# One phase by chunks for the adding of experts, two norms, linear attention, the next norm and the logits

## What was changed

The three phases 9, 10 and 11 become one phase. The expert rows are fetched back in four pieces per buffer instead of two. The two nested norms become one scale, `(var * (1 + eps) + eps^2) ** -0.5`, by two GpSimd operations. ScalarE applies the learned scale and shift while it takes the transposed chunk out of PSUM, and makes the gates of all four chunks by Sigmoid before the exponentials of the first. `elu(q) + 1` is now `max(q + 1, exp(-relu(-q)))`, with two Relu and two Exp on ScalarE and one operation each for q and k on VectorE. The biases of v and of the output are added in PSUM by a matmul with one row of ones; ScalarE copies v out. The output is added into X directly, and the statistics, the norm, the transposing and the logits of each chunk follow within the loop over chunks.

```diff
@@ mx_sync: the fetch of the expert rows
+            for c in range(NCH):
                 for n in range(2):
+                    dst = (U[:, :, :], uT[:, :].rearrange("p (t d) -> p t d", d=D))[n][:, c * CT:(c + 1) * CT, :]
+                    r0 = (n * NT + c * CT) * P
+                    sp.dma_start(dst, y_rows[r0:r0 + CT * P, :].rearrange("(t p) d -> p t d", p=P))\
+                        .then_inc((s.gat0, s.gat1, s.gat2, s.gat3)[c], 16)
...
@@ la_* replace tr_dve, tr_pe, tr_act, tr_pool of n = 2 and 3 and the old la_pe, la_act, la_dve
+        LA_SUM, LA_RS, LA_LN, LA_T, LA_VAR, LA_X = 2 * NCH, 2 * NBATCH + 4, 2 * (NBATCH + NCH), 2 * NCH, 4, 2 * NBATCH + NCH
+        LB_T, LB_G, LB_Q, LB_K, LB_V, LB_A, LB_N, LB_X = (B[4], B[5]), (B[2], B[3]), B[0], B[1], B[3], (B[4], B[5]), (B[6], B[7]), B[2]
         def la_pe(pe, ph):
...
+            def v_proj(c):
                 if c:
                     pe.wait_ge(s.n_v, c)
+                else:
+                    pe.wait_ge(s.n_gate, NCH)
+                pe.matmul(LB_V[:, :].rearrange("p (t d) -> p t d", t=CT), ones[0:1, :],
+                          bc(lbv_row[0:1, :].unsqueeze(1), [1, CT, D]), start=True, stop=False, skip_group_check=True)
                 for j in range(CT):
+                    t = c * CT + j
+                    m = pe.matmul(LB_V[:, j * P:(j + 1) * P], uT[:, t * P:(t + 1) * P], nqkv[:, 2 * D:3 * D],
+                                  start=False, stop=True, skip_group_check=True)
+                m.then_inc(s.n_vps, 1)
...
+            def out_proj(c):
                 pe.wait_ge(s.n_oT, c + 1)
+                pe.matmul(LB_N[0][:, :].rearrange("p (t d) -> p t d", t=CT), ones[0:1, :],
+                          bc(lbp_row[0:1, :].unsqueeze(1), [1, CT, D]), start=True, stop=False, skip_group_check=True)
                 for j in range(CT):
+                    m = pe.matmul(LB_N[0][:, j * P:(j + 1) * P], noT[:, j * P:(j + 1) * P], nproj[:, :],
+                                  start=False, stop=True, skip_group_check=True)
+                m.then_inc(s.n_yps, 1)
...
+            turned(0)
+            turned(1)
+            gate_proj(0)
+            k_proj(0)
+            turned(2)
+            gate_proj(1)
+            q_proj(0)
+            turned(3)
+            gate_proj(2)
+            gate_proj(3)
+            v_proj(0)
+            for i in range(-1, NCH + 3):
+                if has(i - 1):
+                    out_proj(i - 1)
+                if has(i - 2):
+                    x_turned(i - 2)
+                if has(i):
+                    sums(i)
+                if has(i + 2):
+                    k_proj(i + 2)
+                if has(i + 1):
+                    if i >= 0:
+                        v_proj(i + 1)
+                    scores(i + 1)
+                if has(i + 2):
+                    q_proj(i + 2)
+                if has(i):
+                    o_turn(i)
+                if has(i - 3):
+                    logits(i - 3)
             phase_end(pe, "pe", ph)

         def la_act(act, ph):
+            def gates(c):
+                act.wait_ge(s.n_gps, c + 1)
+                act.activation(la_chunk(gate, c), LB_G[c % 2][:, :], ACT.Sigmoid, bias=vec[:, V_LGATE:V_LGATE + 1])\
+                    .then_inc(s.n_gate, 1)

+            def exps(c):
+                act.wait_ge(s.n_k, c + 1)
                 if c:
+                    act.wait_ge(s.n_kf, c)
+                    act.wait_ge(s.n_qf, c)
+                act.activation(z1[:, :], kf[c % 2][:, :], ACT.Relu, scale=-1.0).then_inc(s.n_neg, 1)
+                act.wait_ge(s.n_qps, c + 1)
+                act.activation(z0[:, :], LB_Q[:, :], ACT.Relu, bias=labias[:, 1:2], scale=-1.0).then_inc(s.n_neg, 1)
+                act.wait_ge(s.n_neg, 2 * c + 1)
+                act.activation(z1[:, :], z1[:, :], ACT.Exp, scale=-1.0).then_inc(s.n_exp, 1)
+                act.wait_ge(s.n_neg, 2 * c + 2)
+                act.activation(z0[:, :], z0[:, :], ACT.Exp, scale=-1.0).then_inc(s.n_exp, 1)
...
+            act.preload_act_table(ACT.Sigmoid)
+            normed(0)
+            for c in range(1, NCH):
+                normed(c)
+                gates(c - 1)
+            gates(NCH - 1)
+            act.preload_act_table(ACT.Exp)
+            act.wait_ge(s.n_bias, 2)
+            for i in range(-1, NCH + 2):
+                if has(i - 1):
+                    o_out(i - 1)
+                if has(i + 1):
+                    exps(i + 1)
+                    v_out(i + 1)
+                if has(i - 2):
+                    x_out(i - 2)
             phase_end(act, "act", ph)

         def la_dve(dve, ph):
+            def moments(c, k):
+                for t in range(c * CT, (c + 1) * CT):
+                    m = dve.bn_stats(st6[:, t, :], X[:, t, :])
+                m.then_inc(s.stats_raw, 1)
+                dve.wait_ge(s.stats_raw, LA_SUM + k * NCH + c + 1)
+                for t in range(c * CT, (c + 1) * CT):
+                    m = dve.bn_aggr(mv[:, t, :], st6[:, t, :])
+                m.then_inc(s.stats_ready, 1)
+            def normed(c, k):
+                dve.wait_ge(s.rs_ready, LA_RS + k * NCH + c + 1)
+                for t in range(c * CT, (c + 1) * CT):
+                    m = dve.tensor_scalar(U[:, t, :], X[:, t, :], mv[:, t, 0:1], rs[:, 1, t:t + 1],
+                                          ALU.subtract, ALU.mult)
+                m.then_inc(s.ln_done, 1)
+            def added(c):
+                add_experts(dve, 0, c)
+                dve.wait_ge(s.x_sum, 2 * (c + 1) * CT)
+                moments(c, 0)

+            def gated(c):
+                dve.wait_ge(s.n_gate, c + 1)
+                dve.wait_ge(s.n_kps, c + 1)
                 if c > 1:
                     dve.wait_ge(s.n_att, 2 * c - 2)
+                dve.scalar_tensor_tensor(kf[c % 2][:, :], LB_K[:, :], bk, la_chunk(gate, c), ALU.add, ALU.mult)\
+                    .then_inc(s.n_k, 1)

             def features(c):
                 dve.wait_ge(s.n_exp, 2 * c + 1)
+                dve.scalar_tensor_tensor(kf[c % 2][:, :], kf[c % 2][:, :], 1.0, z1[:, :], ALU.add, ALU.max)\
+                    .then_inc(s.n_kf, 1)
                 dve.wait_ge(s.n_exp, 2 * c + 2)
+                dve.scalar_tensor_tensor(qf[c % 2][:, :], LB_Q[:, :], labias[:, 0:1], z0[:, :], ALU.add, ALU.max)\
+                    .then_inc(s.n_qf, 1)
...
+            def result(c):
+                xc = X[:, c * CT:(c + 1) * CT, :]
                 dve.wait_ge(s.n_yps, c + 1)
+                dve.tensor_tensor(xc, LB_N[0][:, :].rearrange("p (t d) -> p t d", t=CT), xc, ALU.add)\
+                    .then_inc(s.x_new, 1)
+                dve.wait_ge(s.x_new, LA_X + c + 1)
+                moments(c, 1)
...
+            added(0)
+            for c in range(1, NCH):
+                added(c)
+                normed(c - 1, 0)
+            normed(NCH - 1, 0)
+            dve.wait_ge(s.n_bias, 2)
+            for i in range(-1, NCH + 1):
+                if has(i + 1):
+                    gated(i + 1)
+                if has(i):
+                    masked(i)
+                if has(i - 1):
+                    result(i - 1)
+                if has(i + 1):
+                    features(i + 1)
+                if has(i):
+                    divided(i)
+                if has(i - 1):
+                    normed(i - 1, 1)
             phase_end(dve, "dve", ph)

+        def la_pool(pool, ph):
+            for k in range(2):
+                a_, b_ = ((1.0 + LN_EPS, LN_EPS * LN_EPS), (1.0, LN_EPS))[k]
+                for c in range(NCH):
+                    ts = slice(c * CT, (c + 1) * CT)
+                    pool.wait_ge(s.stats_ready, LA_RS + k * NCH + c + 1)
+                    pool.tensor_scalar(rs[:, 0, ts], mv[:, ts, 1], a_, b_, ALU.mult, ALU.add).then_inc(s.rs_var, 1)
+                    pool.wait_ge(s.rs_var, LA_VAR + k * NCH + c + 1)
+                    pool.tensor_tensor(rs[:, 1, ts], rs[:, 0, ts], mhalf[:, 0:CT], ALU.pow).then_inc(s.rs_ready, 1)
...
@@ calls, on every engine the same
+            la_pool(pool, 9)
+            mx_pool(pool, 1, 10)
-            tr_pool(pool, 2, 9, vA_ones, twice=True)
-            nothing(pool, "pool", 10)
-            tr_pool(pool, 3, 11)
-            mx_pool(pool, 1, 12)
```

More of the change, by code:

```diff
@@ L291, in build @@
         we2 = cut(E * 2 * HR, E * HR)
-        xn = sb("xn", [P, CH])
+        gate = cut(3072, NT * P)
+        labias = sb("labias", [P, 2])
         qf = [flat(pA[0]), gl_flat[:, 0:CH]]
@@ L444, in build, with tr_dve @@
         HALF = NT // 2
[L445 to L451, removed]
+        TR_RS = (0, NBATCH + 2)
+        TR_LN = (0, NBATCH + NCH)
+        def tr_dve(dve, n, coef, ph):
+            adds = n
+            first_x = NBATCH if n else 0
             first_rs = TR_RS[n]
-            if n in SHIFTED:
-                dve.memset(uT[64:128, :].rearrange("p (b k) -> p b k", k=SEQ)[:, :, 0:1], 0.0)
```

(138 more changed lines are left out.)

122 lines of the change are left out of this document (33 added, 89 removed).

## The program it belongs to

```python
def _layernorm(x, axis=-1, eps=1e-05):
    m = jnp.mean(x, axis=axis, keepdims=True)
    v = jnp.var(x, axis=axis, keepdims=True)
    return (x - m) / jnp.sqrt(v + eps)

def _L1_attn_ref(x, ...):
    mu = jnp.mean(x, axis=-1, keepdims=True)
    var = jnp.mean(jnp.square(x - mu), axis=-1, keepdims=True)
    xn = (x - mu) * jax.lax.rsqrt(var + LN_EPS) * ln_g + ln_b
    qkv = xn @ w_qkv + b_qkv
    q, k, v = jnp.split(qkv, 3, axis=-1)
    gate = jax.nn.sigmoid(xn @ w_gate + b_gate)
    k = k * gate
    q = jax.nn.elu(q) + 1.0
    k = jax.nn.elu(k) + 1.0
    attn = jnp.einsum('btd,bsd->bts', q, k) * mask        # causal
    out_num = jnp.einsum('bts,bsd->btd', attn, v)
    out_den = jnp.sum(q * jnp.cumsum(k, axis=1), axis=-1, keepdims=True) + DEN_EPS
    return out_num / out_den @ w_proj + b_proj

def _L1_ffn_ref(x, ...):              # shared expert, and 12 routed ones
    ...
    logits = (xf @ Wr + br) / TAU
    top_val, top_idx = jax.lax.top_k(logits, 2)
    ...
    return (ys + yr).reshape(B, T, Dm)

    ...
    x = x + 0.5 * _L1_ffn_ref(_layernorm(x), ...)
    x = x + _L1_attn_ref(_layernorm(x), ...)
    x = x + 0.5 * _L1_ffn_ref(_layernorm(x), ...)
    return x
```

## The kernel as it stood

| what | before |
|---|---|
| time, median of three | 1504.04 us |
| the profiled execution's own time | 1500.89 us |
| span of its records | 1499.1 us |
| PE busy (share of the span) | 1229.8 us (82%) |
| DVE busy | 986.2 us (66%) |
| ACT busy | 842.4 us (56%) |
| POOL busy | 822.1 us (55%) |
| mean granted TensorE clock | 0.917 |
| end of the first mixture of experts (phase 8) | 1189.6 us from the start |
| start of the second (phase 12) | 1310.5 us from the start |

### One profiled run, no edit

How to read it: one execution, slowest core, us unless ns; L and a number is a source line. 1 busy time by engine, 2 the same in 40 slices (tenths; PEclk the granted TensorE clock), 3 DMA queues, 4 the chain that set the end, 5 groups by cost and what they waited for, 6 DMA issues and landing times. The chain is left out here.

```text
span 1499.1 us, 36549 instructions
## 1 busy us (share of the span) xinstructions
PE 1229.8 (82%) x12613; PEld 909.5 (61%) x12614; DVE 986.2 (66%) x2544; ACT 842.4 (56%) x2458; POOL 822.1 (55%) x860
## 2 busy tenths in 40 slices
PE   3899898998889899599989999897978455579783
PEld 1567685676745555257667576673977433449773
DVE  4899568996845566589957799587322456673224
ACT  2799757997434444479975799733343321133332
POOL 2899438995654332288944899442566310126662
PEclk9999999999979999799999999997999757679996
DMA  6001100011000000001110011122555400025554
GB/s 194 16 20 32 26 15 8 20 32 26 15 1 3 3 3 3 1 9 28 25 26 14 8 28 25 26 75 73 166 167 170 122 0 0 28 64 171 168 168 134
DMA packets 69839, 79.21 MB, mean 53 GB/s; under 512 B 26598, under 2 KB 49829, under 8 KB 69541
## 3 DMA queue, kind: packets, MB, share of 16 engines
q1 hardware_dynamic: 64037, 65.49, 15.5%
q0 software_dynamic: 5632, 11.55, 2.8%
HBM read 55.52 MB, written 8.91 MB: 43 GB/s over the span
## 5 line engine op out<-in xcount | busy, mean ns | idle before, releaser
L918 POOL TENSOR_TENSOR rnp<-ss,mhalf 128x16 f32<-128x16 f32 x64 | 186.4, 2912 | 22.7 <-DVE ss L768 22.3
L1991 DVE SCALAR_TENSOR_TENSOR act_b<-bank,vec,gl 128x128 f32<-128x128 f32 x264 | 76.5, 345 | 181.1 <-PE bank L1738 66.7
L1738 PE MATMUL bank<-arena 128*128 128x128 f32 x1056 | 147.7, 294 | 4.4 <-issue 2.1
L2033 POOL DMA_INDIRECT arena<-u_rows,inv_u x88 | 86.1, 978 | 117.4 <-DVE inv_u L1962 43.2
L1814 ACT ACTIVATE gl<-bank,vec 128x128 f32<-128x128 f32 x264 | 77.9, 365 | 126.1 <-PE bank L1738 95.1
L1738 PEld LDWEIGHTS bank<-arena 128*128 128x128 f32 x1056 | 137.3, 207 | 12.6 <-issue 7.3
L850 ACT ACTIVATE pA<-bank,nb,rn 128x128 f32<-128x128 f32 x256 | 113.3, 464 | 12.8 <-DVE nb L779 12.4
L850 ACT ACTIVATE pB<-bank,nb,rn 128x128 f32<-128x128 f32 x256 | 113.3, 462 | 9.3 <-DVE nb L779 9.0
L1538 DVE TENSOR_REDUCE act_b<-bank 128x2 f32<-128x512 f32 x128 | 79.5, 684 | 47.6 <-PE bank L1427 47.6
L913 POOL TENSOR_TENSOR arena<-arena 128x512 f32<-128x512 f32 x64 | 105.2, 1644 | 7.9 <-DVE arena L743 7.9
L2039 POOL DMA_INDIRECT y_rows<-stg,inv_u x88 | 87.2, 990 | 36.7 <-issue 22.6
(11 more groups left out here) (326 smaller groups left out, 3303.8 us busy)
## 6 DMA issues: line engine op xcount, KB each, us to landing
arena<-in_L_ffn_We SPq DMA_DIRECT2D x88, 384.0 KB
arena<-arena SPq DMA_DIRECT2D x64, 128.0 KB, 2.3
arena<-in_L_ffn_We SPq DMA_DIRECT2D x3, 768.0 KB, 7.2
arena<-U SPq DMA_DIRECT2D x32, 64.0 KB
u_rows<-U SPq DMA_DIRECT2D x2, 1024.0 KB, 5.2
U<-y_rows SPq DMA_DIRECT2D x4, 512.0 KB, 5.4
uT<-y_rows SPq DMA_DIRECT2D x4, 512.0 KB, 6.2
arena<-U SPq DMA_DIRECT2D x32, 63.5 KB
```

The costliest lines, as they stand in the source:

```text
L918: pool.tensor_tensor(rnp[:, :], ss[:, 1, :], mhalf[:, :], ALU.pow).then_inc(s.rn_self, 1)
L1738: m = pe.matmul(bank[q % 2][:, j * P:(j + 1) * P], we1[q][:, half * HR + j * P:half * HR + (j + 1) * P], xT[:, q, :], start=True, stop=True)
L2033: pool.indirect_dma_start(xg[:, n % XG, :], None, u_rows[:, :], bass.IndirectOffsetOnAxis(ap=inv_u[:, 0, n:n + 1], axis=0))\
```

## Forecast, written ahead of the run

No engine was taken as full in the old 120.8 us; TensorE's list with hand-overs was to set the new loop. Start 32, loop 49 and tail 11 make 92 us, 29 less: 1475 us, range 1464 to 1489.

## Measured

The edit saved 2.7% of the run time.

The changed kernel took 1462.64 us (median of four executions, 1461.87 to 1464.44) against 1504.78 us for the kernel before, now the median of four: a ratio of 0.973, with a 95% interval of 0.9713 to 0.9748. By this ratio it is some 40.6 us less, by the two medians 42.1 us.

A forecast was written before the change was run, and what follows sets the result against it.

The forecast's parts named there:

- the old stretch: Between the two mixtures of experts, 1189.8 to 1310.5 us: 120.8 us, no engine full, engines waiting for one another.
- the removal: In the chunk loop: the sigmoid's reciprocal, 3.35 us per chunk, and several smaller VectorE passes go, all on the chain.
- The start: From the beginning of the stretch between the mixtures of experts to the first scores: 32 us.
- the tail behind the loop: After the four attention chunks: last output, statistics, norm, transposing and logits, 11 us.
- Adding, statistics and norming: Before the first scores: VectorE about 15 us, then four normings and a GpSimd wait some 6 more.
- the wait for GpSimd: Before the first scores: counted together with the four normings as some 6 us.
- The rest of the start: Before the first scores: last transposing, two gate projections, Sigmoid, Exp table and first features, about 11 us.
- the loop, priced at 14.5 us per chunk: Four attention chunks: TensorE's list of some 12 us with two hand-overs sets the pace; 49 us, last chunk shorter.
- the two hand-overs: In each attention chunk, passing through ScalarE and VectorE: with TensorE's some 12 us they make about 14.5 us.
- The strongest way to the other side: TensorE's clock stays near 0.5, 25 us per chunk, stretch 145 us, kernel 1528 us; slower by over 0.5%: chance 0.04.
- the end of the kernel, with its finer fetch: After the second mixture of experts: time left unchanged by the forecast.

## Looking back

### Why the prediction was right in direction and too small

The main cause of the measured gain is the order of VectorE's list in the loop over chunks: the next chunk's gated k and features now stand ahead of this chunk's division, not behind it. With only that order undone in the changed kernel, the loop took 62.0 us again, where the changed kernel's took 42.1 and the old one's 62.6, and the ratio to the kernel before rose from 0.973 to 0.9845, 17 us of the 40.6 (by the two intervals some 5 us more or less).

How much a cause costs depends on the others. With the old gate's addition and reciprocal put back, undoing the order cost 26 us (0.9754 to 0.9926); the two passes cost 3.6 us in the new order, which is within the intervals, and 12 us in the old. The runs do not add up to the gain: with both undone the loop was 74.7 us, longer than the old kernel's. The new order was not put into the old kernel, so the runs show that the short loop needs this order and not that the order alone would have made it.

The other two parts of the gain, by the traces, are 10.4 us behind the loop and 9.5 us ahead of it. The first comes from the next norm, transposing and logits inside the loop: with these put into a phase of their own behind it, the kernel lost 9.6 us by the ratio, and in the trace 8.3 us behind the loop and 5.3 us in it, where TensorE's steps fell to the lower clock. The second was not tested as a whole. From the start of the stretch to the last norming it takes 19.4 us instead of 20.5. From there to the first scores it takes 9.7 us instead of 18.1, with the first gate and k already projected by then and no reciprocal to wait for; without its reciprocal the old kernel's start was 3.3 us shorter.

Point by point:

- **That no engine was full in the old stretch, and that they waited for one another, was right.** In the old chain VectorE and ScalarE worked 8.3 us per chunk, from the division to the output projection, while TensorE had no place in the chain. Afterwards TensorE was busy 9.4 of 10.9 us in a middle chunk.
- **That the reciprocal lay on the chain was right for the old kernel; that its removal shortened the new one was not what the runs show.** With the reciprocal of the old kernel replaced by a pass of some 0.43 us, which leaves the gates out, it took 13.4 us less (ratio 0.9911), against 11.7 us for four times the difference in length. Put back into the changed kernel with the addition of 1, the 15.1 us of work cost 3.6 us by the medians' ratio (0.9754 against 0.973), and 1.6 us in the traces. In the old order on top of the change it cost 12 us. So a pass has no price of its own here; the order sets it. The prediction named the removal first among what goes and gave the new order of VectorE's list no term. It also put all the removed passes on the chain, where those that make q's minimum and maximum and take v out of PSUM were not in it.
- **The start, priced at 32 us, measured 29.1; the tail behind the loop, priced at 11 us, measured 9.2.** Both were priced too long, by 2.9 and 1.8 us. Adding, statistics and norming took 20.5 us, where the sum had 21; the wait for GpSimd was only 0.4 us, as its two operations per chunk hid behind the adding of the next chunk. The rest of the start took 8.6 us, where the sum had 11.
- **The step that failed is the loop, priced at 14.5 us per chunk and 49 us for four.** The middle chunks took 10.9 and 10.0 us and the loop 42.1 us; that is 7 of the 12 us by which the stretch was overpriced. TensorE does set it, as forecast: with the two bias matmuls of each chunk left out, the two middle chunks went to 8.6 and 7.8 us and the ratio to 0.9698. But its steps were priced by rows taken at a granted clock of 0.64 to 0.84, 1.6 us for a projection of 512 columns; at the clock of 1.00 that the loop got, one takes 1.0 us, and TensorE was busy 9 us per chunk, not 12. And the two hand-overs, for which the sum left 2.5 us, cost 0.6 us on ScalarE and 0.8 us for VectorE's addition, of which 0.4 us lie behind a transposing.
- **The strongest way to the other side, a clock near 0.5 through the loop and 25 us per chunk, did not come.** The granted clock was 0.52 in the first 20 us, when TensorE was busy for 6.8 us of them, nearly all off the chain. TensorE had been busy in 8.1 of the 8.9 us before the first scores, and the clock stood at 0.97 to 1.00 through the middle of the loop. Only near the end, after TensorE had waited for VectorE's last division, did it fall back to 0.50.
- **What the clock gave by itself stays open.** The granted clock was 0.67 to 0.80 in the chunks of the old loop and 1.00 in the middle chunks of the new one. In the old kernel TensorE's steps in the chain, from the projection to the end of the sums, took about 9 us per chunk at a clock of 0.78 to 0.84; an estimate from these numbers is that the full clock would shorten them by less than 2 us per chunk, some 7 us in all, of the 20.5 us that the loop lost. A run with useless matmuls in TensorE's waits was no faster (ratio 1.0008), but it raised the clock during those matmuls and not in these steps (0.81 and 0.83), so it decides nothing. In the new loop, where the chain runs through TensorE, the clock pays: with the order undone, some three fifths of a chunk's loss were TensorE's steps at the lower clock, which fell after TensorE had waited 2.3 us. How much of the 17 us would remain at a constant clock was not measured. That run also held back TensorE's next k projection, which stands ahead of v and the scores in its list, so order and list were not separated further.
- **That the end of the kernel, with its finer fetch, would not change was right within 0.3 us.** VectorE's wait before its first addition there is 11.3 us in both kernels, ended by the fetch in the old one and by GpSimd's queue in the new, and from the first addition to the end of the span it is 13.5 us before and 13.2 after.

The Trainium skill (TensorE: Matmul & The Clock Gate, Part 1: The HAM clock gate) gives two levels, 1.2 and 2.4 GHz, between which TensorE's clock moves by how busy it was. The trace agrees with the levels: the pair of records for the output's bias took 1.12 us in a middle chunk, where the granted clock was 1.00, and 2.00 us in the last one, from 1257.9 us on, where it was 0.50.

### What to carry to other kernels

Where engines take turns, ask of every pass not how long it is but what waits behind it in its engine's list: the next chunk's preparation needs nothing of this chunk, but if it stands behind this chunk's last step in the list, it starts only then, and here a pass of 3.8 us then cost 12 us over the loop; ahead of that step it lay where the engine waited anyway, and cost some 3.6 us. When such a reordering hands the loop to TensorE, price TensorE's steps at the clock that a busy TensorE gets, and bound the other case by rows at the lower level. To learn whether a gain rests on an order or on an amount of work, put the work back in the new order, and the order back without the work; the two numbers together say more than either, but they need not add up to the gain. And when a run is meant to raise the clock, read the clock in the steps that hold up the others, not its mean over the chunk.

### What the runs showed of the hardware that was not expected

A matmul with one row of weights costs as much as a full one. These groups of the kernel after (busy us and mean ns of one behind the first bar) are the bias of v, with one row, and the q projection of the same 512 columns with 128:

```profile
L2082 PE MATMUL bank<-lbv_row,ones 1*128 1x512 f32 x8 | 4.5, 640 | 0.8 <-ACT arena L2190 0.8
...
L2075 PE MATMUL bank<-uT,nqkv 128*128 128x512 f32 x8 | 4.1, 593 | 0.0
```

Each of the eight records pairs with another for one product. So the biases, which before rode along in VectorE's passes of 0.7 us that took v and the output out of PSUM, now take TensorE about 1.1 us each at full clock, and TensorE is the engine that sets the loop.

A reciprocal of 128x512 took 3.35 us on VectorE, eight times the 0.42 us of a plain pass of that shape. The Trainium skill (VectorE: DVE Perf Modes, Walkthrough: the 8-slice pipeline in each mode) says that the reciprocal is made by an iterative division with a repeat count of 8. The trace fits a repeated pass, with 3353 ns against 422 ns; it does not show the count, as against a pass of that shape with two inputs (683 ns) the reciprocal is five times as long.

In the kernel after, GpSimd's last indirect store of the first mixture of experts ended at 1183.3 us, and its queue held the phase until 1190.7 us. For these 7.4 us no engine computed, while the expert rows were being fetched. The kernel before shows the same wait in the same place (7.5 us), and the finer fetch does not shorten it.
